# Layer-norm factors applied after the products, and quantising steps moved from GpSimd to VectorE

## The chip, the cores and the metric

One Trainium2 chip, eight cores. Every core runs the same program on one half of the 256 tokens of one of the four batches; it works out both halves as long as a stage needs all tokens, and its own 128 tokens from then on. Nothing is exchanged between cores. The metric is the device time in microseconds of the slowest core, the median over runs. Engines are called as in the profile: PE is TensorE, DVE is VectorE, ACT is ScalarE, POOL is GpSimd, SP is SyncE (here it only issues DMAs).

## The reference

A block of eight residual layers on x (4, 256, 256), each of the form `x = x + tanh(g) * f(layernorm(x))`:

```
s0  state space layer (16 states, scan over 256 tokens) on the context
s1  mixture of experts (8 experts, top 2) and a shared expert
s2  smooth-quantised int8 expert pair
s3  ternary SwiGLU, one scale per matrix
s4+sa  cross attention, 16 heads, RMS-normed q and k
s5  BitNet SwiGLU: rows quantised to int8, silu(gate) * up, rms_norm * ln_weight, quantised again, down
s6  attention over features: out = x_norm @ softmax(q k^T)
s7  SwiGLU with group-ternary weights (groups of 64), RMS norm, down
```

Layer norm is `(x - mean) / sqrt(var + 1e-5)` per row, without gain. The group-ternary weight is `w + (clip(round(w/scale), -1, 1) * scale - w)` in bf16, and the two roundings of the subtraction and the addition are part of what is computed.

## The kernel before

The program is written with explicit engines and semaphores. `sig(key, label)` counts a semaphore up when an instruction ends, `at(key, label)` waits for it. Each engine's instructions come from generators, one per stage (`s0` to `s7`, `attention`) or per side task (`keys`, `values`, `ternary`, `group_ternary`, `casts`, `copy7`), and each generator yields a start time before a piece of work. `interleave` merges them by these times: the table `T`, shifted by `SHIFT` for each engine and task, with a few steps (`GS`, `G7`, `C7` and others). The times only set the order of the instructions in each engine's queue; an engine then goes through its queue in order and waits at each semaphore. `WARM` is the number of matmuls on a zero tile that TensorE does at nine places before it has real work.

From the end of s2 on, a core has its residual rows in `xo` (128 tokens x 256). Each stage begins with `own_ln`: DVE takes statistics of `xo` (BN_STATS, BN_AGGR), adds 1e-5 (`lnv`), POOL raises to the power -0.5 (`ln`, L438), and DVE writes `hO = (xo - mean) * rstd` (L1369). TensorE transposes `hO` into the bank `Z0`, ACT copies it out (`hTO`, or `hTh` and the remainder `hTl` as two fp32r parts in s3 and s7), and the products follow.

In s5 the row maximum of `hO` gives the int8 scale; the row goes through rounding (`hr5`, `hq5`), a bf16 transpose and four chunks of gate and up products. For each chunk ACT takes the Silu (L855), DVE multiplies with the up half (L1810, `hs5`), ACT sums the squares (L862), POOL multiplies by the norm weights `lnw` (L516). DVE takes maxima of the weighted product (L1819), POOL the power of the mean square (L519), and after a few scalar steps DVE quantises in two halves (L1831, L1832) for the transposes and the down product.

The side task `group_ternary` prepares the three bf16 matrices `q7g`, `q7u`, `q7d` (128 x 2048) of s7. ACT takes Abs and Sign of a matrix (L598, L604); for each quarter of 512 columns TensorE takes group means, DVE does a maximum (L1421) and a threshold (L1424), and POOL does four steps: sign times scale (L542), times threshold (L545), minus w (L548), plus w (L551). They share the buffer `tmpb[2]`, so ACT's Abs of the next matrix waits for the last quarter of the one before. ACT then copies each matrix to fp32r (`copy7`, L612), and s7 needs the last copy.

## Time and profile before

| | |
|---|---|
| runs | 268.31, 270.23, 269.87 us; median 269.87 |
| profiled execution | 268.2 us, of which the span of the slowest core is 266.1 us |
| spans of the eight cores | 263.1 to 266.1 us |
| PE busy | 190.9 us (72%) |
| DVE busy | 170.5 us (64%) |
| ACT busy | 142.1 us (53%) |
| POOL busy | 120.7 us (45%) |
| mean granted TensorE clock | 0.861 to 0.877 of full speed |

In a timeline row the columns are: start in us, length in us (of the whole group where several instructions are merged, whose number stands behind the x), engine, line, operation, output and inputs, shapes, and in brackets the idle time before it with what ended it. Buffer numbers are left out, so `bk` is any PSUM bank and `ar` any tile of the shared region `ar` (in s5 `hs5`, `hr5` and `hq5`). A row of DVE digits on the page gives the busy share of 40 equal slices, in tenths; a slice is 6.65 us here.

### The profile page before, as it was taken

How to read it: one execution, taken by the hardware profiler on the slowest of the kernel's cores; microseconds unless marked ns; L12 is line 12 of the kernel's file. 1: busy time of each engine (PE TensorE's matmuls, PEld its weight loads, DVE VectorE, ACT ScalarE, POOL GpSimd, SP SyncE). 2: the span in 40 equal slices, each digit the busy share in tenths (PEclk: the TensorE clock that was granted, in tenths of full speed). 3: DMA queues.
4: the chain of work that ended last, by engine and by line, in shares of the span. 5: the costliest groups of instructions: out<-in, count | busy, mean ns of one | idle time of the engine just before them, and what ended most of it. 6: DMA issues, size and time to landing. Idle time of an engine off the chain costs nothing.

```text
span 266.1 us, 2889 instructions; the slowest of 8 cores (263.1 to 266.1 us)
## 1 busy us (share of the span) xinstructions
PE 190.9 (72%) x905; PEld 130.7 (49%) x905; DVE 170.5 (64%) x370; ACT 142.1 (53%) x267; POOL 120.7 (45%) x137
## 2 busy tenths in 40 slices
PE   8199277774799999942485779999899975006674
PEld 3044132222688788832342358379689952003273
DVE  4569699998855333359988985225687548427433
ACT  8476847787748681224044555685375284601152
POOL 5010748740100425754947331036858846990800
PEclk9856869999559999995569999999999999555998
DMA  7999800005994356000300000000460000000000
GB/s 162 319 317 354 302 4 4 0 0 166 278 319 141 92 170 246 30 1 2 132 26 0 1 0 2 0 0 2 150 245 2 0 0 0 1 0 2 0 0 20
DMA packets 4782, 23.23 MB, mean 87 GB/s; under 512 B 536, under 2 KB 672, under 8 KB 3104
## 3 DMA queue, kind: packets, MB, share of 16 engines
q1 hardware_dynamic: 4768, 23.06, 27.1%
q8 instruction: 7, 0.11, 0.2%
q14 instruction: 7, 0.06, 0.1%
HBM read 22.93 MB, written 0.13 MB: 87 GB/s over the span
## 4 chain that ended last, share of the span: by engine, by line
PE 39%; DVE 27%; POOL 13%; issue 12%; ACT 4%; DMA 3%; SPq 1%; POOLq 0%; DVEq 0%; ACTq 0%
PE bk L884 36%; DVE ssm L1522 4%; DVE ssm L1527 3%; DMA kT<-in_q3u 3%; POOL tmpb L548 2%; POOL tmpb L545 2%; POOL q7d L551 2%; POOL tmpb L542 2%; ACT tmpb L583 2%; DVE ssk L1433 2%; DVE ringT L1438 1%; POOL lnbuf L438 1%; PE bk L1260 1%; DVE q5d L1397 1%; POOL rk L530 1%
## 5 line engine op out<-in xcount | busy, mean ns | idle before, releaser
L456 POOL TENSOR_TENSOR ssm<-ssm 128x512 f32<-128x512 f32 x16 | 20.9, 1316 | 21.6 <-ACT ssm L713 21.6
L884 PE MATMUL bk<-hAT,ringT 128*128 128x256 f32 x112 | 30.3, 421 | 0.0
L884 PEld LDWEIGHTS bk<-hAT,ringT 128*128 128x128 f32 x112 | 23.7, 214 | 3.7
L470 POOL TENSOR_TENSOR ar<-t,ar 128x256 f32<-128x256 f32 x11 | 8.9, 813 | 31.8 <-ACT ar L745 20.6
L1545 DVE TENSOR_TENSOR t<-th,bk 128x256 f32<-128x256 f32 x19 | 8.0, 420 | 23.6 <-ACT th L753 23.6
L884 PE MATMUL bk<-ringT,ar 128*128 128x256 f32 x88 | 22.4, 380 | 0.1
L1522 DVE TENSOR_TENSOR_SCAN ssm<-bk,ssm 128x512 f32<-128x512 f32 x16 | 19.4, 1213 | 1.5 <-POOL ssm L456 1.5
L884 PE MATMUL bk<-busy 128*128 128x512 bf16 x64 | 19.3, 454 | 1.2 <-DVE busy L1349 1.2
L884 PE MATMUL bk<-ssm,ident 128*128 128x512 f32 x34 | 18.9, 651 | 1.6 <-DVE ssm L1527 1.6
L884 PE MATMUL bk<-ar,hAT 96*128 96x512 bf16 (+1 forms) x24 | 8.2, 414 | 15.9 <-DVE ssm L1527 10.6
L438 POOL TENSOR_TENSOR lnbuf<-lnbuf,mhalf 128x1 f32<-128x1 f32 (+1 forms) x8 | 4.9, 612 | 31.0 <-DVE lnbuf L1363 31.0
L705 ACT ACTIVATE bk<-ssm,nega 128x255 f32<-128x255 f32 x32 | 13.9, 467 | 7.0 <-DVE ssm L1522 6.4
L753 ACT ACTIVATE th<-bk 128x256 f32<-128x256 f32 x18 | 6.9, 384 | 19.5 <-PE bk L884 19.4
L884 PE MATMUL bk<-stage,lead 128*128 128x512 f32 x32 | 17.0, 645 | 0.0
L884 PEld LDWEIGHTS bk<-ringT,ar 128*128 128x128 f32 x88 | 15.8, 190 | 2.5 <-POOL ar L470 0.5
L884 PEld LDWEIGHTS bk<-ar,hAT 96*128 96x128 bf16 (+1 forms) x24 | 3.3, 179 | 25.6 <-DVE ssm L1527 19.6
L542 POOL TENSOR_TENSOR tmpb<-tmpb 128x512 bf16<-128x512 bf16 x8 | 9.2, 1153 | 13.8 <-ACT tmpb L604 8.3
L884 PEld LDWEIGHTS bk<-busy 128*128 128x128 bf16 x64 | 7.1, 115 | 11.7 <-issue 6.3
L1322 PE MATMUL bk<-identb,ar 128*128 128x128 bf16 x8 | 1.2, 306 | 16.0 <-DVE ar L1832 16.0
L530 POOL TENSOR_TENSOR rk<-ssk,mhalf 128x4 f32<-128x4 f32 x8 | 8.3, 1036 | 8.9 <-DVE ssk L1435 8.6
L828 ACT ACTIVATE ar<-bk,nb,rq 128x256 f32<-128x256 f32 x16 | 8.9, 561 | 3.8 <-DVE nb L1762 3.4
L1527 DVE TENSOR_TENSOR ssm<-ssm,bk 128x512 f32<-128x512 f32 x16 | 10.5, 660 | 0.0
(304 smaller groups left out, 538.3 us busy)
## 6 DMA issues: line engine op xcount, KB each, us to landing
ringT<-in_w SPq DMA_DIRECT2D x14, 384.0 KB, 4.7
ssm<-in_wq SPq DMA_DIRECT2D x1, 2048.0 KB, 13.6
ringT<-in_wo SPq DMA_DIRECT2D x1, 2048.0 KB, 10.2
kT<-in_q3u SPq DMA_DIRECT2D x1, 1024.0 KB, 8.1
stage<-in_q7g SPq DMA_DIRECT2D x1, 1024.0 KB, 10.7
stage<-in_q7u SPq DMA_DIRECT2D x1, 1024.0 KB, 13.4
kT<-in_q3g SPq DMA_DIRECT2D x1, 1024.0 KB, 16.6
val<-in_q3d SPq DMA_DIRECT2D x1, 1024.0 KB, 20.0
```

The costliest lines, as they stand in the source:

```text
L438: g.tensor_tensor(lnr[:, 0:n], lnv[:, 0:n], mhalf[:, 0:n], ALU.pow).then_inc(*sig(f"{k}.pool", "lnr"))
L456: g.tensor_tensor(two(ssm_u[:, n % NU, :]), bcs[:, n % NB, :].unsqueeze(1).broadcast_to([P, 2, S]), sdu[:, :, :], ALU.mult).then_inc(*sig( ...
L470: g.tensor_tensor(ac[:, p % 3, :], t2[:, p % 3, :], wb[:, c, :], ALU.mult).then_inc(*sig("s1.pool", "act", p))
L530: g.tensor_tensor(rk[:, c], ssk[:, c], mhalf[:, 0:4], ALU.pow).then_inc(*sig("kp.pool", "rk", n))
L542: g.tensor_tensor(sg, sc, sg, ALU.mult).then_inc(*sig(K, "ss", n, j))
L705: i = s.activation(halves(DA[n % 2])[:, e, 1:], sdl[:, e, 1:], ACT.Exp, scale=nega[:, e, n:n + 1])
L753: s.activation(th[:, c % 2, :], ring[c % len(ring)][:, 0:S], ACT.Silu, scale=scale).then_inc(*sig(f"{k}.act", "th", c))
L828: s.activation(pm4[:, j % 3, h, :], half(SCB[j % 3], h), ACT.Exp, bias=nb4[:, c], scale=rq[:, 1, c], accum_out=den4[:, c]).then_inc(*sig(" ...
L884: return t_.matmul(dst, lhsT, rhs, start=start, stop=stop, skip_group_check=True)
L1522: v.tensor_tensor_scan(row, DA[n % 2][:, :], row, 0.0, ALU.mult, ALU.add).then_inc(*sig(K, "scan", n))
L1527: v.tensor_tensor(row, row, half(BC[m % NB], 1).unsqueeze(1).broadcast_to([P, 2, S]), ALU.mult).then_inc(*sig(K, "hc", m))
L1545: v.tensor_tensor(out2, th[:, c % 2, :], bank[:, S:], ALU.mult).then_inc(*sig(K, "t2", c))
```

## The change

1. `own_ln` for s3, s4, s5 and s7 only centres: `hO = xo - mean`, without waiting for POOL. The factor comes later: in s3 and s7 as the scale of the Silu and in the residual's factor, in s4 the RMS norm of q takes it up by a changed epsilon (POOL does no power there), in s5 the int8 scale is taken against the standard deviation (POOL now takes the power +0.5, of `lnv` and of the mean square). In s6 the rows are not centred at all ahead of the transposes, which read `xo`; a term `mean * rstd * g` is taken from `xo` before the residual.
2. In s5 the products with `lnw` go from POOL to DVE, chunk by chunk beside the maxima; POOL keeps the two powers. The scalar steps are ordered anew: fewer before the second quantisation, more behind the first and behind the second.
3. The last two group-ternary steps (`rounded`) go from POOL to DVE, for all 12 quarters.
4. `T`, `SHIFT`, the steps and `WARM` have new numbers, so that many instructions of side tasks stand elsewhere in their queues.

The core of the diff:

```diff
-WARM = dict(start=9, conv=9, dt=3, soft=10, hT=3, own=7, gu5=0, quant5=0, six=2, dn7=0)
+WARM = dict(start=11, conv=10, dt=2, soft=10, hT=3, own=9, gu5=0, quant5=0, six=1, dn7=0)
...
             def s5():
-                yield T["s5"] + 1
-                ln("s5")
-                for c in range(4):
-                    yield T["s5"] + 7.6 + 1.5 * c + 3
-
-                    pool.wait_ge(*at("s5.act", "sq", c))
-                    if c == 0:
-                        pool.wait_ge(dma_sem("lnw"), 16)
-                    part = hs5[:, c * S:c * S + S]
-                    g.tensor_tensor(part, part, lnw[:, c * S:c * S + S], ALU.mult).then_inc(*sig("s5.pool", "v", c))
+                yield T["s5"] + 1.2
+                pool.wait_ge(*at("s5.dve", "lnv"))
+                g.tensor_tensor(LN["s5"][3][:, 0:1], LN["s5"][2][:, 0:1], phalf[:, 0:1], ALU.pow).then_inc(*sig("s5.pool", "lnr"))
                 yield T["s5"] + 17.2
                 pool.wait_ge(*at("s5.dve", "ms"))
-                g.tensor_tensor(v5[:, 20:21], v5[:, 18:19], mhalf[:, 0:1], ALU.pow).then_inc(*sig("s5.pool", "r"))
+                g.tensor_tensor(v5[:, 20:21], v5[:, 18:19], phalf[:, 0:1], ALU.pow).then_inc(*sig("s5.pool", "r"))
...
-                        yield t + 0.4 + GS * 3
-                        pool.wait_ge(*at(K, "q", n, j))
-                        g.tensor_tensor(m1, m1, w, ALU.subtract).then_inc(*sig(K, "d", n, j))
-                        yield t + 0.4 + GS * 4
-                        pool.wait_ge(*at(K, "d", n, j))
-                        g.tensor_tensor(w, w, m1, ALU.add).then_inc(*sig(K, "q7", n, j))
...
-                sc = wmean[:, 0:1] if k == "s3" else 1.0
+                sc = c6v[:, 0:1] if k == "s3" else LN[k][3][:, 0:1]
...
-                pe.wait_ge(*at(f"{k}.dve", "h", 0))
+                pe.wait_ge(*(at("s5.dve", "x") if k == "s6" else at(f"{k}.dve", "h", 0)))
+                src = xo if k == "s6" else hO
...
             def own_ln(k, before):
+
+                K = f"{k}.dve"
+                lnst, lnmv, lnv, _ = LN[k]
                 yield T[k]
-                ln_stats(k, [xo[:, :]], at(*before))
+                dve.wait_ge(*at(*before))
+                v.bn_stats(lnst[:, 0, :], xo[:, :]).then_inc(*sig(K, "bn", 0))
+                dve.wait_ge(*at(K, "bn", 0))
+                v.bn_aggr(lnmv[:, 0, :], lnst[:, 0, :]).then_inc(*sig(K, "ag", 0))
+                dve.wait_ge(*at(K, "ag", 0))
+                if k != "s6":
+                    v.tensor_scalar(hO[:, :], xo[:, :], lnmv[:, 0, 0:1], None, ALU.subtract).then_inc(*sig(K, "h", 0))
+                v.tensor_scalar(lnv[:, 0:1], lnmv[:, 0:1, 1], 1e-5, None, ALU.add).then_inc(*sig(K, "lnv"))
                 yield T[k] + 2
-                ln_apply(k, [xo[:, :]], [hO[:, :]])
...
+            def rounded(n, j):
+                K = "g7.dve"
+                m1, w = [b[:, 512 * j:512 * j + 512] for b in (tmpb[2], q7b[n])]
+                dve.wait_ge(*at("g7.pool", "q", n, j))
+                v.tensor_tensor(m1, m1, w, ALU.subtract).then_inc(*sig(K, "d", n, j))
+                dve.wait_ge(*at(K, "d", n, j))
+                v.tensor_tensor(w, w, m1, ALU.add).then_inc(*sig(K, "q7", n, j))
...
-                for n in range(4):
-                    yield t + 7.6 + 1.5 * n + 1.2
-                    bank = WRK[n % 2]
-                    dve.wait_ge(*at("s5.act", "th", n))
-                    v.tensor_tensor(hs5[:, n * S:n * S + S], th[:, n % 2, :], bank[:, S:], ALU.mult).then_inc(*sig(K, "hc", n))
+                for n in range(5):
+                    if n:
+                        m = n - 1
+                        yield t + 7.6 + 1.5 * m + 2.4
+                        part = hs5[:, m * S:m * S + S]
+                        dve.wait_ge(*at("s5.act", "sq", m))
+                        if m == 0:
+                            dve.wait_ge(dma_sem("lnw"), 16)
+                        v.tensor_tensor(part, part, lnw[:, m * S:m * S + S], ALU.mult).then_inc(*sig(K, "v", m))
+                        dve.wait_ge(*at(K, "v", m))
+                        v.tensor_reduce(c(44 + m), part, AXX, ALU.max, apply_absolute_value=True).then_inc(*sig(K, "vp", m))
+                    if n < 4:
+                        yield t + 7.6 + 1.5 * n + 1.2
+                        bank = WRK[n % 2]
+                        dve.wait_ge(*at("s5.act", "th", n))
+                        v.tensor_tensor(hs5[:, n * S:n * S + S], th[:, n % 2, :], bank[:, S:], ALU.mult).then_inc(*sig(K, "hc", n))
...
             def s6():
                 yield from own_ln("s6", ("s5.dve", "x"))
+                dve.wait_ge(*at("s6.pool", "lnr"))
+                v.tensor_scalar(c6v[:, 4:5], LN["s6"][3][:, 0:1], tg[:, 3:4], None, ALU.mult).then_inc(*sig("s6.dve", "f"))
+                dve.wait_ge(*at("s6.dve", "f"))
+                v.tensor_scalar(c6v[:, 5:6], c6v[:, 4:5], LN["s6"][1][:, 0, 0:1], None, ALU.mult).then_inc(*sig("s6.dve", "mf"))
+                dve.wait_ge(*at("s6.dve", "mf"))
+                dve.wait_ge(*at("s6.pe", "hT"))
+                v.tensor_scalar(xo[:, :], xo[:, :], c6v[:, 5:6], None, ALU.subtract).then_inc(*sig("s6.dve", "xm"))
                 yield T["s6"] + 5
+                dve.wait_ge(*at("s6.dve", "xm"))
                 dve.wait_ge(*at("s6.pe", "dn"))
-                residual("s6", AR[:, 0:D], tg[:, 3:4])
+                residual("s6", AR[:, 0:D], c6v[:, 4:5])
```

Where the instructions stand. First DVE's queue in s5, from the last step of the first quantisation's factors to the last gate product. The rows `tmpb<-bk` and `tmpb<-tmpb` are the mean and threshold steps of q7d's quarters, `ar<-th,bk` is a gate product. Before:

```order
L1805 TENSOR_SCALAR v<-v,wmean 128x1
L1421 TENSOR_SCALAR tmpb<-bk 128x512
L1424 SCALAR_TENSOR_TENSOR tmpb<-tmpb 128x512
L1810 TENSOR_TENSOR ar<-th,bk 128x256
L1421 TENSOR_SCALAR tmpb<-bk 128x512
L1424 SCALAR_TENSOR_TENSOR tmpb<-tmpb 128x512
L1810 TENSOR_TENSOR ar<-th,bk 128x256 x3
```

After (`ar<-ar,stage` is the product with `lnw`):

```order
L1831 TENSOR_SCALAR v<-v,wmean 128x1
L1832 TENSOR_SCALAR v<-v 128x1
L1833 RECIPROCAL v<-v 128x1
L1834 TENSOR_SCALAR v<-v 128x1
L1426 TENSOR_SCALAR tmpb<-bk 128x512
L1429 SCALAR_TENSOR_TENSOR tmpb<-tmpb 128x512
L1426 TENSOR_SCALAR tmpb<-bk 128x512
L1850 TENSOR_TENSOR ar<-th,bk 128x256
L1429 SCALAR_TENSOR_TENSOR tmpb<-tmpb 128x512
L1843 TENSOR_TENSOR ar<-ar,stage 128x256
L1845 TENSOR_REDUCE v<-ar 128x1
L1850 TENSOR_TENSOR ar<-th,bk 128x256
```

More scalar steps and a second mean step stand ahead of the first gate product, and each chunk's weight product and maximum stand between two gate products.

Next POOL's queue in the same stage, up to the power of the mean square (`v<-v`). Before:

```order
L548 TENSOR_TENSOR tmpb<-tmpb,q7d 128x512
L516 TENSOR_TENSOR ar<-ar,stage 128x256
L551 TENSOR_TENSOR q7d<-q7d,tmpb 128x512
L516 TENSOR_TENSOR ar<-ar,stage 128x256
L542 TENSOR_TENSOR tmpb<-tmpb 128x512
L516 TENSOR_TENSOR ar<-ar,stage 128x256
L545 TENSOR_TENSOR tmpb<-tmpb 128x512
L516 TENSOR_TENSOR ar<-ar,stage 128x256
L548 TENSOR_TENSOR tmpb<-tmpb,q7d 128x512
L551 TENSOR_TENSOR q7d<-q7d,tmpb 128x512
L519 TENSOR_TENSOR v<-v,mhalf 128x1
```

After:

```order
L509 TENSOR_TENSOR lnbuf<-lnbuf,phalf 128x1
L535 TENSOR_TENSOR tmpb<-tmpb 128x512
L538 TENSOR_TENSOR tmpb<-tmpb 128x512
L535 TENSOR_TENSOR tmpb<-tmpb 128x512
L538 TENSOR_TENSOR tmpb<-tmpb 128x512
L535 TENSOR_TENSOR tmpb<-tmpb 128x512
L538 TENSOR_TENSOR tmpb<-tmpb 128x512
L512 TENSOR_TENSOR v<-v,phalf 128x1
```

Three quarters' two steps are left ahead of the power, where there were three quarters' four steps and four weight products.

Last ACT's queue at the beginning of s1, with the router's exponential (`w1a,s1v`) and the Silu of the expert chunks (`th<-bk`). Before:

```order
L566 ACT_TABLE_LOAD
L753 ACTIVATE th<-bk 128x256 x2
L566 ACT_TABLE_LOAD
L726 ACTIVATE w1a,s1v<-lg,s1v 128x8 x2
L566 ACT_TABLE_LOAD
L753 ACTIVATE th<-bk 128x256
```

After:

```order
L553 ACT_TABLE_LOAD
L740 ACTIVATE th<-bk 128x256 x3
L553 ACT_TABLE_LOAD
L713 ACTIVATE w1a,s1v<-lg,s1v 128x8 x2
L553 ACT_TABLE_LOAD
L740 ACTIVATE th<-bk 128x256 x2
```

The exponential stands behind the third Silu and not behind the second.

## Rows read from the trace of the kernel before

**Rows 1.** The page: its head, and DVE's busy tenths in 40 slices.

```profile
span 266.1 us, 2889 instructions; the slowest of 8 cores (263.1 to 266.1 us)
...
DVE  4569699998855333359988985225687548427433
```

**Rows 2.** The chain in order of time: start, length, engine and line.

```profile
239.27 0.52 POOL v L519
```

**Rows 3.** Timeline of POOL in the fifth stage.

```profile
223.05 1.15 POOL L545 TENSOR_TENSOR tmpb<-tmpb 128x512 bf16<-128x512 bf16 x1
224.28 1.48 POOL L548 TENSOR_TENSOR tmpb<-tmpb,q7d 128x512 bf16<-128x512 bf16 x1
...
230.85 0.72 POOL L516 TENSOR_TENSOR ar<-ar,stage 128x256 f32<-128x256 f32 x1
```

**Rows 4.** Timeline of DVE in the fifth stage.

```profile
215.86 0.48 DVE L1381 SCALAR_TENSOR_TENSOR xo<-bk,tg,xo 128x256 f32<-128x256 f32 x1 [3.69 <-PE bk L884]
...
217.89 0.41 DVE L1369 TENSOR_SCALAR hO<-xo,lnbuf 128x256 f32<-128x256 f32 x1 [0.67 <-POOL lnbuf L438]
...
219.81 0.29 DVE L1802 TENSOR_SCALAR ar<-ar 128x256 bf16<-128x256 f32 x1
...
222.08 0.42 DVE L1810 TENSOR_TENSOR ar<-th,bk 128x256 f32<-128x256 f32 x1 [0.41 <-ACT th L855]
...
223.14 1.60 DVE L1424 SCALAR_TENSOR_TENSOR tmpb<-tmpb 128x512 bf16<-128x512 bf16 x1
...
229.06 0.15 DVE L1816 TENSOR_SCALAR v<-v 128x1 f32<-128x1 f32 x1
...
239.89 0.21 DVE L1824 TENSOR_SCALAR v<-v 128x1 f32<-128x1 f32 x1 [2.32 <-POOL v L519]
...
242.34 0.43 DVE L1832 TENSOR_SCALAR ar<-ar 128x512 bf16<-128x512 f32 x1
...
245.19 0.48 DVE L1381 SCALAR_TENSOR_TENSOR xo<-bk,v,xo 128x256 f32<-128x256 f32 x1 [0.74 <-PE bk L884]
```

**Rows 5.** Timeline of PE in the expert stage.

```profile
84.31 1.89 PE L884 MATMUL bk<-hAT,ringT 128*128 128x256 f32 x8
...
87.15 0.39 PE L884 MATMUL bk<-w3T,esel 72*128 72x256 bf16 x2 [0.47 <-ACT w3T L730]
```

**Rows 6.** Timeline of DVE at the start: two operations of 512 columns.

```profile
22.66 0.69 DVE L1495 TENSOR_TENSOR ssm<-ssm 128x512 f32<-128x512 f32 x1
...
25.96 0.28 DVE L1511 COPY ar<-ar 32x512 bf16<-32x512 bf16 x1
```

**Rows 7.** Timeline of ACT in the fifth to the seventh stage.

```profile
215.83 1.91 ACT L598 ACTIVATE tmpb<-q7d 128x2048 bf16<-128x2048 bf16 x1
...
220.49 0.39 ACT L846 ACTIVATE ar<-bk 128x256 bf16<-128x256 bf16 x1 [0.95 <-PE bk L1298]
...
227.16 1.89 ACT L612 ACTIVATE w<-q7g 128x2048 fp32r<-128x2048 bf16 x1
...
252.00 1.91 ACT L612 ACTIVATE w<-q7d 128x2048 fp32r<-128x2048 bf16 x1 [2.66 <-POOL q7d L551]
```

**Rows 8.** Timeline of PE from the fifth to the seventh stage.

```profile
244.94 2.54 PE L884 MATMUL bk<-busy 128*128 128x512 bf16 x7
248.49 0.44 PE L1042 MATMUL bk<-ident,hO 128*128 128x128 f32 x2 [1.01 <-DVE hO L1369]
...
254.69 0.39 PE L884 MATMUL bk<-w,hTh 128*128 128x256 f32 x1 [1.21 <-DVE hTl L1708]
```

**Rows 9.** Timeline of ACT in the expert stage: the router's table load.

```profile
79.48 1.28 ACT L566 ACT_TABLE_LOAD   x1
```

**Rows 10.** Timeline of DVE in the expert stage: the last routing step.

```profile
84.52 0.17 DVE L1592 TENSOR_TENSOR w<-w1a,w 128x16 bf16<-128x16 f32 x1
```

**Rows 11.** Timeline of DVE in the third stage.

```profile
122.39 1.11 DVE L1655 TENSOR_SCALAR v<-v 128x2 f32<-128x2 f32 x1
```

**Rows 12.** Timeline of PE at the start: the warm-up behind `dt`.

```profile
15.85 1.46 PE L884 MATMUL bk<-busy 128*128 128x512 bf16 x3
```

114 lines of the change are left out of this document (68 added, 46 removed).

## The prediction

> **What bounds the kernel now.** I read the page first. The span is 266.1 us and no engine is full over it: the digits of VectorE (DVE) stand at 8 and 9 only around 120 to 155 us and near 193 [rows 1]. So every stretch has its own limit, and I went on to the chain that ended last, in order of time. From 222 to 240 us nearly all of its pieces are POOL's, and the last of them is POOL's power at 239.27 [rows 2]. The timelines of that stretch, the fifth stage, tell why. POOL goes through four group-ternary steps of 1.15 us per quarter of the weight matrix q7d, and the products with the norm weights (L516) and the power (L519) stand in the same queue behind them [rows 2, 3]. VectorE has its sum of squares ready at 229.06 and can use the power only at 239.89 [rows 4]: almost 11 us. That is the stretch that the change is made for. Three others matter: the expert stage, where TensorE is nearly dense (a chunk of gate and up reads 1.89 us and the next instruction starts 1.72 us behind its start; it stands still 0.47 us before the routing weights) [rows 5], the third stage, where VectorE is dense [rows 1], and the hand-over to the last stage.
>
> I count times in the fifth stage from R = 215.86, the start of the attention's residual on VectorE. Before, the last quantised piece starts at 242.34, R + 26.48, and ends at R + 26.91 [rows 4]; I call this end V.
>
> **The new prices.** VectorE gets 24 bf16 additions of 128x512 (two per quarter, three matrices). The trace has no such row. From above they cost what the f32 one with both inputs in SBUF costs, 0.69 us; from below what a bf16 copy of 512 columns costs, 0.28 [rows 6]. I take 0.42, between them, what a 256-column f32 product takes [rows 4]: two bf16 elements then go in the time of one f32, as the short copy speaks for. The Trainium skill, "VectorE: DVE Perf Modes", section on the perf-mode tier table, says that a tensor_tensor on bf16 in SBUF runs at twice the f32 rate; by it each would be an estimated 0.42 too, and no row here shows one.
>
> The second price is the collision. VectorE's threshold step at 223.14 takes 1.60 us where it otherwise takes 0.69. POOL's step of 223.05 ends at 224.20, and VectorE's ends 0.54 later; POOL's next one, issued at 224.28, then takes 1.48 instead of 1.15 [rows 3, 4]. So the two hold each other off, for whole instructions. The new additions read two SBUF tensors just as that step does, and I charge them like it: each that is issued while POOL is in a 1.15 us step waits for its end, and costs POOL up to 0.4. The Trainium skill, "SBUF — State Buffer", section on who interferes with whom, calls this an exclusive lock that covers VectorE instructions with two SBUF inputs; the trace agrees with its 1.60. It speaks against the change: work moved off POOL still meets POOL.
>
> **Term 1, the fifth stage: -4.2 us.** The residual (0.48) is now followed by the two additions of q7u's last quarter, so the statistics start at R + 1.20 and not R + 0.52. The row centring no longer waits for POOL's power: the idle 0.67 before L1369 goes, and the maximum is taken meanwhile [rows 4]. Both cancel; the int8 row is started at R + 3.97, before at 219.81, R + 3.95. ScalarE's Abs of q7d waits for those additions: it starts at R + 1.33, not at 215.83, and with the Sign behind it (1.9 each) the copy L846 comes at R + 4.95, not R + 4.63 [rows 7]. On VectorE five more scalar steps of 0.15 to 0.2 us and one mean step of 0.68 now stand ahead of the first gate product, so it starts at R + 7.2 where it was at 222.08, R + 6.2. From there each of four chunks is a chain over two engines: product 0.42, Square and its sum 0.6 on ScalarE, weight product 0.42, maximum 0.42. Two of the weight products fall on a POOL step and lose about 1 us each, and ScalarE's 1.9 us weight copy (as at 227.16) now stands before the last Square but ends about when that is ready [rows 7]. The last maximum ends at R + 17.1. One rounding pair (0.4 + 0.4, held about 1.4 by POOL) and the sums bring the mean square to R + 19.6, POOL's power ends at R + 20.2, and VectorE goes on at R + 20.3, before at 239.89, R + 24.0: -3.75. From there to the first quantising step it has three scalar steps, not five: -0.45. V moves from R + 26.9 to R + 22.7.
>
> **Term 2, the sixth and the start of the seventh stage: -0.2.** After V VectorE has 3.3 us of steps (three scalars, mean, threshold, four additions) ahead of the residual, which stood at 245.19, V + 2.42 [rows 4]; now V + 3.35. But the transposes wait for TensorE's warm-up too: seven end at 244.94 + 2.54 = V + 4.7, nine end at about V + 5.1 (two more of 0.21), and xo is there at V + 3.9. They start at V + 5.2, before at 248.49, V + 5.7, since nothing is left to centre. The residual of stage six starts at V + 7.2. The last rounding pair waits for POOL's last step until V + 8.0, so q7d's copy to fp32r (1.9 us, before at 252.00 [rows 7]) ends at V + 10.8, and the first matmul of the last stage stands at V + 11.6; before it was at 254.69, V + 11.9 [rows 8]: -0.3. The Silu with a factor per row costs 0.1 more once at the end.
>
> **Term 3, the expert stage: +1.3.** The table of start times puts the router's exponential behind the third Silu on ScalarE; the table load was at 79.48, behind the second [rows 9]. The third chunk is done about 81 (84.31 less a chunk of 1.72 and two down products of about half that), so the load starts at 81.4. VectorE's last routing step stood 5.2 us behind the load, ending at 84.7 [rows 9, 10]; now it ends at 86.7. TensorE has ended its fifth chunk at 84.31 + 1.72 = 86.03 [rows 5] and waits 0.7. Then it does the spread of the weights only behind the sixth chunk and directly ahead of a down product that needs them through a ScalarE copy (about 0.6) and a POOL product (0.7): another 1.3. Together 2.0 against 0.47 before, less one group mean of 0.22 that leaves this stage.
>
> **Term 4, the third stage: +0.5.** VectorE gets four rounding pairs (3.4 us) and one more threshold step (0.7) here. It loses collisions: the step of 122.39 takes 1.11 us although it is of two columns, a loss of 0.9 [rows 11]; with four or five such stretched ones between 120 and 140 us, and half the POOL steps, I take 3 us back as an estimate. What is left, 4.1 - 3 = 1.1, is partly beside waits for TensorE in this stage; I charge half.
>
> **Small terms.** The start loses one warm-up matmul of three that take 1.46 and stand before a matmul on the path: -0.4 [rows 12]. The fourth stage gains 0.1; ahead of the attention two warm-ups more and a later first Square: +0.3. Within the attention the four pairs on VectorE stand beside dense TensorE work with two buffers: 0; without that cover up to 3.4.
>
> **The sum**: -4.2 - 0.2 + 1.3 + 0.5 - 0.4 - 0.1 + 0.3 = -2.8 us. The profiled execution took 268.2 us (266.1 in the span), 1.7 below the median of 269.87. It gives 265.4 for such an execution, and 267.1 against the median; I say 267.0.
>
> **Rivals.** (a) The collisions in the fifth stage don't happen or are short. Then VectorE goes on at about R + 18, term 1 is -6.5 and the time 264.7. For it: after its second quarter POOL waits for VectorE. Against: POOL's two steps of the first quarter come out just where the first weight product stands. (b) The gain is cancelled: the additions cost 0.69. On the path stand two at the stage's start, two before the power, two ahead of q7d's copy and eight in the third stage: 14 x 0.27 = 3.8, so 270.9, same. For it: every two-tensor row of 512 columns takes 0.68 or more. Against: the copy of 0.28. (c) Slower: the third stage. VectorE is dense there and POOL still has eight steps and its powers of 1 us. If each of the eight additions is held by one, at 0.6 on average, it is +4.8 more and the time 271.9; it decides from +2.8, that is from five of them held. Against: POOL often waits for VectorE there.
>
> **How the numbers follow.** The forecast (265.5 to 268.5) 0.42, (a) and gains like it 0.22, (b) 0.20, (c) 0.16. About 1% (2.7 us) is what a measurement of this kernel tells from no change. The forecast's centre is at that border, so half of it counts as faster: 0.21 + 0.22, and a little of (b) for cheap additions: 0.45. Slower takes nearly half of (c) and the worst of (b): 0.15. Same has 0.40. The range of 8 in 10 goes from 263.5 to 270.8.
>
> **What would show it.** Right: the power L512 ends about 20 us behind the attention's residual; the new additions at L1409 and L1411 read 0.4 us, and above 1 us where POOL is busy; TensorE has two waits of together 2 us after the fifth and sixth chunk; the first matmul of the last stage is 11 to 12 us behind V. Wrong: the additions at 0.69, a power still behind a queue of POOL steps, or a third stage longer by 3 us.

## The result, and the profile after

| | before | after |
|---|---|---|
| first comparison, 4 runs each: median | 269.09 us | 271.56 us |
| its ratio, with the 95% interval | | 1.011 [1.006, 1.017] |
| the same two kernels again, 12 runs of after: median | 268.09 us | 268.63 us |
| its ratio | | 1.003 [1.001, 1.005] |
| profiled execution, its span | 268.2, 266.1 us | 272.57, 270.9 us |

The first comparison is the result on record: slower by 1.1%, where 267.0 us and a range of 263.5 to 270.8 were forecast. In some executions the cores of one die run at a lower clock and take longer, and as two of the four of after in the first comparison were such, its ratio rests on the other two. The second comparison, made because the cores disagreed, puts the loss at 0.3%. The view of the cores says why the two can differ (span and mean granted clock of each):

```profile
core 3: 263.3 us, clock 0.880
core 4: 267.8 us, clock 0.846
core 5: 270.9 us, clock 0.832
```

The cores run one program on data of one shape, and 7.6 us lie between two of them; before, it was 3 (263.1 to 266.1, [rows 1]). A longer span goes with a lower TensorE clock. The metric takes the slowest core. The page of after, core 5; the last row is the granted clock in tenths, 40 slices of 6.77 us:

```profile
span 270.9 us, 2923 instructions; the slowest of 8 cores (263.3 to 270.9 us)
PE 205.4 (76%) x914; PEld 139.1 (51%) x914; DVE 179.4 (66%) x408; ACT 142.6 (53%) x267; POOL 88.4 (33%) x108
PEclk9958659999588889995557799999779999755979
```

POOL fell from 120.7 to 88.4 us and DVE rose from 170.5 to 179.4. A clock fall is a stretch in which the granted clock is 1.2 GHz (0.50 in a row) and not 2.4 GHz (1.00). Core 3 has the fewest of them, so the steps are read there. The fifth stage on DVE, with R = 217.00 (answers to [rows 4]):

```profile
217.00 0.48 DVE L1378 SCALAR_TENSOR_TENSOR xo<-bk,tg,xo 128x256 f32<-128x256 f32 x1 [2.98 <-PE bk L871]
217.40 0.41 DVE L1409 TENSOR_TENSOR tmpb<-tmpb,q7u 128x512 bf16<-128x512 bf16 x1
217.85 0.42 DVE L1411 TENSOR_TENSOR q7u<-q7u,tmpb 128x512 bf16<-128x512 bf16 x1
218.19 0.42 DVE L1368 BATCH_NORM_STATS2 lnbuf<-xo 128x6 f32<-128x256 f32 x1
...
225.64 1.37 DVE L1843 TENSOR_TENSOR ar<-ar,stage 128x256 f32<-128x256 f32 x1
...
228.37 1.16 DVE L1843 TENSOR_TENSOR ar<-ar,stage 128x256 f32<-128x256 f32 x1 [0.58 <-ACT t L849]
...
230.89 0.43 DVE L1843 TENSOR_TENSOR ar<-ar,stage 128x256 f32<-128x256 f32 x1 [0.58 <-ACT t L849]
...
233.79 0.42 DVE L1845 TENSOR_REDUCE v<-ar 128x1 f32<-128x256 f32 x1
...
235.09 1.25 DVE L1411 TENSOR_TENSOR q7d<-q7d,tmpb 128x512 bf16<-128x512 bf16 x1
237.39 0.27 DVE L1861 TENSOR_SCALAR v<-v 128x1 f32<-128x1 f32 x1 [0.67 <-DVE v L1857]
...
239.46 0.43 DVE L1867 TENSOR_SCALAR ar<-ar 128x512 bf16<-128x512 f32 x1
...
243.48 0.48 DVE L1378 SCALAR_TENSOR_TENSOR xo<-bk,v,xo 128x256 f32<-128x256 f32 x1
```

POOL's power, ACT's copy of q7d and TensorE's first matmul of the last stage (answers to [rows 2, 7, 8]), core 3, a view each:

```profile
236.73 0.56 POOL L512 TENSOR_TENSOR v<-v,phalf 128x1 f32<-128x1 f32 x1 [0.68 <-DVE v L1857]
```

```profile
248.75 1.91 ACT L599 ACTIVATE w<-q7d 128x2048 fp32r<-128x2048 bf16 x1 [3.46 <-DVE q7d L1411]
```

```profile
251.45 0.39 PE L871 MATMUL bk<-w,hTh 128*128 128x256 f32 x1 [1.29 <-DVE hTl L1727]
```

The power ends at R + 20.29, VectorE goes on at R + 20.39, V is R + 22.89. So the fifth stage came as forecast and the time did not. This table has the parts of the program, as mean over the cores of one profiled execution. The scan part goes from the start to the last scan step, each other part from there or from the residual before it to its own residual; "attention" is s4 and sa, from the residual of s3 to that of the cross attention:

```
us                       scan   expert   s2     s3   attention   s5   s6+s7
                         part   stage
before                  57.7    60.6   34.0   13.0    49.2    29.3   18.3
after                   57.9    62.6   34.8   12.8    52.1    26.5   17.4
after_again             57.7    61.0   34.8   12.8    52.8    26.5   17.6
```

What s5 to s7 gain (-3.7 and -3.6) the attention takes back (+2.9 and +3.6), with about 0.9 in s2 and 0.4 to 2.0 in the expert stage. The timeline of TensorE at the start of the attention, before and then after, core 3 each:

```profile
187.85 1.02 PE L884 MATMUL bk<-ones,ar 128*128 128x1 f32 x8
189.28 2.83 PE L884 MATMUL bk<-kT,ssm 128*128 128x256 f32 x12 [0.41 <-DVE rq L1749]
193.15 1.13 PE L884 MATMUL bk<-kT,ssm 128*128 128x256 f32 x4 [1.03 <-ACT ar L828]
```

```profile
188.40 1.02 PE L871 MATMUL bk<-ones,ar 128*128 128x1 f32 x8 [0.92 <-DVE rq L1772]
189.89 1.97 PE L871 MATMUL bk<-kT,ssm 128*128 128x256 f32 x8 [0.47 <-DVE rq L1772]
...
196.49 0.66 PE L1248 MATMUL bk<-ident,ar 128*128 128x128 f32 x4 [0.53 <-POOL ar L504]
```

The residual of s3 stands at 166.88 before and 165.91 after. The scores (`kT,ssm`) start 22.40 and 23.98 us behind it, and a new wait of 0.92 us stands ahead of them. It is for the third RMS factor (`rq`), which stands on VectorE behind the mean and the threshold step of a quarter of q7u. It stood behind them before as well; what is new is that the mean step itself waits, for TensorE's group product, which now stands one group of products later in TensorE's queue. VectorE in after, core 3:

```profile
186.23 0.69 DVE L1426 TENSOR_SCALAR tmpb<-bk 128x512 bf16<-128x512 f32 x1 [0.59 <-PE bk L871]
```

Two warm-up matmuls more ahead of the stage (`own`) add 0.4 us. The whole attention takes 48.98 us on this core before and 51.09 after. On other cores it takes more. The same stretch, 188 to 200 us of after, on cores 3, 4 and 5 (busy time of each engine, then the granted clock):

```profile
188.00:200.00 12.00, 10.23 (x60) 8.19 (x61) 9.43 (x25) 6.02 (x21) 8.92 (x13) 1.00 0.73 218
...
188.00:200.00 12.00, 10.56 (x60) 9.03 (x61) 7.65 (x21) 5.30 (x18) 6.16 (x7) 0.86 0.61 218
...
188.00:200.00 12.00, 10.61 (x53) 8.98 (x54) 6.21 (x16) 4.78 (x14) 6.04 (x7) 0.72 0.52 172
```

Clock 1.00, 0.86 and 0.72 (a mean of 2.4 and 1.2 GHz) go with an attention of 51.09, 51.91 and 53.26 us: one stretch at 1.2 GHz costs 0.8, two cost 2.2. Core 5's `kT,ssm` x8 reads 3.75 us (not shown) where core 3's reads 1.97.

### The profile page after: what moved, and what is told of

The parts are those of the page before. It is cut to its first block and busy times, and to the rows that moved or that the text cites. A ratio compares the mean times of both kernels' runs of the same rounds, so it can differ in the third digit from the quotient of the medians.

```text
span 270.9 us, 2923 instructions; the slowest of 8 cores (263.3 to 270.9 us)
## 1 busy us (share of the span) xinstructions
PE 205.4 (76%) x914; PEld 139.1 (51%) x914; DVE 179.4 (66%) x408; ACT 142.6 (53%) x267; POOL 88.4 (33%) x108
## 5 line engine op out<-in xcount | busy, mean ns | idle before, releaser
L871 PE MATMUL bk<-ringT,ar 128*128 128x256 f32 x88 | 23.3, 392 | 1.4 <-POOL ar L472 1.3
L871 PE MATMUL bk<-busy 128*128 128x512 bf16 x73 | 21.1, 442 | 1.2 <-DVE busy L1337 1.2
L871 PE MATMUL bk<-ssm,ident 128*128 128x512 f32 x34 | 19.5, 667 | 1.6 <-DVE ssm L1538 1.6
L535 POOL TENSOR_TENSOR tmpb<-tmpb 128x512 bf16<-128x512 bf16 x8 | 9.4, 1179 | 29.3 <-DVE tmpb L1429 29.3
L871 PE MATMUL bk<-stage,lead 128*128 128x512 f32 x32 | 18.9, 704 | 0.0
L871 PEld LDWEIGHTS bk<-ar,hAT 96*128 96x128 bf16 (+1 forms) x24 | 3.3, 179 | 25.3 <-DVE ssm L1538 18.8
L871 PEld LDWEIGHTS bk<-busy 128*128 128x128 bf16 x73 | 8.0, 112 | 12.5 <-issue 6.0
L740 ACT ACTIVATE th<-bk 128x256 f32<-128x256 f32 x14 | 5.4, 384 | 15.8 <-PE bk L871 15.8
L1426 DVE TENSOR_SCALAR tmpb<-bk 128x512 bf16<-128x512 f32 x8 | 5.5, 684 | 9.3 <-PE bk L871 9.2
L440 POOL TENSOR_TENSOR lnbuf<-lnbuf,mhalf 128x2 f32<-128x2 f32 (+1 forms) x6 | 3.8, 629 | 24.0 <-DVE lnbuf L1351 13.3
```

What stands on the lines that cost most here:

```text
L535: g.tensor_tensor(sg, sc, sg, ALU.mult).then_inc(*sig(K, "ss", n, j))
L740: s.activation(th[:, c % 2, :], ring[c % len(ring)][:, 0:S], ACT.Silu, scale=scale).then_inc(*sig(f"{k}.act", "th", c))
L871: return t_.matmul(dst, lhsT, rhs, start=start, stop=stop, skip_group_check=True)
L1426: v.tensor_scalar(sc, (AT if n else AR)[:, :], 1e-8, None, ALU.max).then_inc(*sig(K, "sc", n, j))
```

## The experiments

My theory after this was: the loss is (1) a later start of the scores, (2) clock falls on TensorE behind its new pauses there, (3) side work on VectorE ahead of the attention's last copy. Rivals: the new additions as such, the collisions, the warm-up numbers, the router's place. A pair in brackets is the 95% interval of the ratio to before. Stage times are means over the cores of the profiled execution unless a core is named. The expected times of the runs up to `filled_pauses` were set against 271.6 us for the changed kernel; it took 268.6 when it was run again, so they lie some 3 us too high, and the stages decide.

**Code and numbers apart.** `old_code_new_numbers` is the kernel before with part 4's numbers; `new_code_front_numbers` is parts 1 to 3 with the numbers of before for nearly everything ahead of s5, and after's from there.

```diff
-T = dict(s0=-8.06, st=42.63, sx=79.71, h1=79.66, wb=93.88, s1=86.25, s2=109.5,
+T = dict(s0=-8.17, st=28.78, sx=65.96, h1=66.0, wb=81.72, s1=72.13, s2=97.26,
```

> The kernel before, with nothing changed but the table of start times, the shifts, the steps and the warm-up counts, which are those of the changed kernel (part 4 of the change alone). Theory A (the new order loses, the new computation gains): the 8 router products stand ahead of the first expert chunk and the exponential behind the third Silu, so the expert stage is 1 to 2 us longer on the slow cores; the fourth RMS step of q stands behind a mean step of the side task, TensorE waits some 0.9 us for it, the table load of the softmax comes 1.2 us later behind the residual of the fourth stage (16.6 us, before 15.3), and some cores show new stretches at the lower clock around 145 and 193 us; nothing is gained in the fifth stage (29.3 us from residual to residual); 271 to 274 us. Rival B (the four added group-ternary pairs and threshold steps on VectorE are what delays the attention and starves TensorE): 268.5 to 270 us, since VectorE has none of them here.

Measured 285.96 us as the median of four, 278.21 at the lowest and 279.98 in the profiled one, against 268.18: slower by 3.7% at the least, more than either theory said. All eight cores have a clock fall in the attention (55.1 us), with none of the new additions there. But s5 takes 26.9 us, where the expectation had 29.3: the order alone takes 2.4 us off that stage, and s6 and s7 take 22.0, 3.7 more.

> The changed kernel's computation (parts 1 to 3), with the numbers of the kernel before for everything ahead of the fifth stage and for the side tasks; only the fifth to seventh stage keep the changed kernel's numbers, moved by 8.3 so that they follow. The instructions ahead of the fifth stage then stand almost as before, with the roundings added on VectorE. Theory A: expert stage (61.9 us from the last scan step to xo on most cores), score start and attention as before, no new stretches of low clock; fifth stage 26.5 to 27.5 us from residual to residual, sixth and seventh together 17.1 us; 264.5 to 266.5 us, a ratio to before of 0.985 to 0.99. Rival B (the roundings on VectorE cause the losses wherever they stand): third stage and attention are longer and the low clock appears at 145 and 190 us as in the changed kernel; 268.5 to 271 us.

Measured 267.89, 0.998 [0.995, 1.001]. The attention takes 48.99 on all cores and s2 32.8 (before 34.0), but s3 14.3, and s6 and s7 20.7: the last stage waits, since q7d is late. The time lies between the two theories. In this order only one of q7u's four rounding pairs stands on VectorE ahead of the attention's last probability copy. So the attention can be as short as before with the new code; what the additions cost where q7d is ready in time is read from `combined` below.

**Part 3 undone.** `round_pool`: the two roundings back on POOL, in after.

```diff
+                        yield t + 0.4 + GS * 3
+                        pool.wait_ge(*at(K, "q", n, j))
+                        g.tensor_tensor(m1, m1, w, ALU.subtract).then_inc(*sig(K, "d", n, j))
...
-                        if j > 1:
-                            yield tp_g7u(n, j) + 0.8 + G7D
-                            rounded(n, j - 2)
```

> The changed kernel with part 3 alone undone: the last two group-ternary steps of all 12 quarters are on GpSimd again, at their old places in the queue (steps of 1.9); all numbers are those of the changed kernel. Theory A: the expert stage and the attention stay as long as in the changed kernel (score table load 16.5 us behind the residual), the fifth stage loses 1 to 3 us of its gain because the power of the mean square stands behind GpSimd's steps again; 272 to 275 us. Rival B: the third stage and the attention recover what they lost (2 us and more on the slow cores) and the fifth stage loses 2, so 268 to 271 us.

Measured 278.15, 1.038 [1.030, 1.046]; attention 54.8, s5 25.3, s6 and s7 22.3. Taking the additions off VectorE does not bring the attention back in this order. Nor does it lengthen s5: POOL's power ends 20.28 us behind the residual (core 3), as in after, since only ten of the twelve steps of three quarters stand ahead of it. The rest come behind it, q7d is late, and s6 and s7 pay.

**Parts alone**, on the kernel before: `weight_products_only` (part 2), `roundings_only` (part 3), `norms_and_products` (parts 1 and 2, with after's numbers from s5 on).

> The kernel before with part 2 alone, in its plainest form: the four products with the norm weights go from GpSimd to VectorE, chunk by chunk, each followed by its maximum; norms, roundings, scalar steps and all numbers stay as before. Theory A (the fifth stage's gain came from taking these products out of GpSimd's queue): from residual to residual it falls from 29.3 to 27 to 28.3 us, all other stages stay; 266.5 to 268 us against 268.2. Rival F (the gain came from the roundings and the late norm): GpSimd's four group-ternary steps per quarter still stand ahead of its power, so 29 us or more, 268 to 269 us.

Measured 267.71, 0.999 [0.996, 1.001]; s5 29.2 (before 29.3), as rival F said. Part 2 brings 0.1 us: the products had been waiting behind POOL's steps, and so does the power.

> The kernel before with part 3 alone: the last two group-ternary steps of all 12 quarters on VectorE, norms, weight products on GpSimd and all numbers as before. Theory A (what frees GpSimd's power in the fifth stage is part 3): from residual to residual 27 to 28.3 us in the fifth stage instead of 29.3, third stage 32.6 to 32.9 us instead of 33.9; 266 to 267.5 us. Rival F2 (it needs the late norm and the shorter scalar chain): 29 us or more, 268 to 269 us.

Measured 267.58, 0.999 [0.997, 1.001]; s5 25.0, so -4.4 with part 3 alone, s2 32.7 (-1.2); attention 51.7 and s6 and s7 20.8, so +2.5 each. The stages missed the expectation, which had the attention unchanged.

> Parts 1 and 2 without part 3: norms applied late, products with the norm weights on VectorE, all four group-ternary steps on GpSimd, and the kernel before's numbers (the fifth and sixth stage's own instructions with the new ones). It stands beside the run with the front's numbers, which has the roundings on VectorE as well. Theory A (what frees the fifth stage is part 3, since the power of the mean square stands behind GpSimd's four steps a quarter): 28.5 to 29.3 us from residual to residual in the fifth stage, third stage 33.8 us again (32.8 with the roundings on VectorE), 266.5 to 268 us. Rival F2 (the late norm and the shorter scalar chain bring the gain): fifth stage 27.5 us or less, 265 to 266.5 us.

Measured 273.78, 1.021 [1.018, 1.023], 6 us above what was expected; s5 28.6, s6 and s7 24.2, and TensorE waits ahead of the last stage (core 6):

```profile
259.05 0.58 PE L870 MATMUL bk<-w,hTh 128*128 128x256 f32 x1 [5.77 <-DVE hTl L1720]
```

This run and `new_code_front_numbers` differ in part 3 and in some shifts of s3 (13.1 and 14.3 us): 273.78 and 267.89 us. How long s5 takes depends on how many POOL steps stand ahead of the power, and steps that only move behind it make q7d late. So s5 to s7 have to be read together: 47.6 us before, 47.5 with part 2 alone, 47.6 with part 3 undone (`round_pool`), 45.8 with part 3 alone, 43.9 and 44.1 in after. Part 3 is worth 1.8 us there by itself and 3.7 in the new order.

**One number at a time, on after.** `warm_before` has the old `WARM`:

```diff
-WARM = dict(start=11, conv=10, dt=2, soft=10, hT=3, own=9, gu5=0, quant5=0, six=1, dn7=0)
+WARM = dict(start=9, conv=9, dt=3, soft=10, hT=3, own=7, gu5=0, quant5=0, six=2, dn7=0)
```

> The changed kernel with the warm-up counts of the kernel before (start 9, conv 9, dt 3, own 7, six 2) and nothing else. Theory A (and B): the counts stand beside waits, the start moves by at most 0.4 us and the clock's falls stay where they are; 271 to 272 us. Rival C (the warm-up counts decide when the clock falls on which core, by how they shift the phases): the low clock leaves 145 to 153 us or 193 to 197 us on the slow cores, and the time is 268.5 to 270 us.

Measured 269.78, 1.007 [1.004, 1.009]. The falls stay (attention 51.9 to 53.3 on all cores) and s7 has one on every core, so the warm-up numbers are not what makes after slow. The time up to the first scan step is 29.56 us, after's 29.13 (before: 29.14). That fits the 0.4 of the warm-up, but does not show it: the other runs with after's counts have 29.0 to 29.6.

`router_order_back` puts the router's exponential behind the second Silu:

```diff
-s7=233.32, ... r1=69.78; "pe.routing": -1.72, "act.routing": 0.27, "dve.routing": -0.73
+s7=233.32, ... r1=69.52; "pe.routing": -0.68, "act.routing": -0.22, "dve.routing": -1.6
```

> The changed kernel with the router alone put back to its old places: one chunk ahead of the router products on TensorE, the exponential behind the second Silu on ScalarE, the logits' steps one product earlier on VectorE. Theory A (the expert stage is longer because the routing weights come late): TensorE's waits of 0.4 and 1.3 us behind the fifth and sixth chunk go or shrink below 0.5 us together, the granted clock no longer reads 0.81 between 84 and 100 us, and from the last scan step to xo it is 61 us or less on the slow cores (63.7 in the changed kernel); 269.5 to 271 us. Rival D (the stage is bound elsewhere, and the clock of 0.81 there is a thing of the chip): the waits move to the following chunks, the span to xo stays above 62.5 us on some cores, 271.5 us.

Measured 267.47, 0.998 [0.996, 1.000]; expert stage 59.7 on average (61.0 in `after_again`), so 1.3 us come back. But of the two waits only the first went. Core 3 of after, then core 2 of this run:

```profile
84.59 0.33 PE L1051 MATMUL bk<-identb,w 128*72 128x128 bf16 x2 [0.42 <-DVE w L1603]
...
89.85 1.13 PE L871 MATMUL bk<-ringT,ar 128*128 128x256 f32 x4 [1.33 <-POOL ar L472]
```

```profile
86.90 1.13 PE L863 MATMUL bk<-ringT,ar 128*128 128x256 f32 x4 [1.33 <-POOL ar L464]
```

The expectation, both waits below 0.5 us together, missed. The other half of the gain lies ahead of the first down product, which stands 20.3 us behind the last scan step in `after_again` at best and 19.5 here: the eight narrow router products (`small,hAT`) are again behind the first expert chunk.

`mean_step_after_rms` moves the mean step of q7u's second quarter behind the factors:

```diff
-        tp_g7u = lambda n, j: tp_g7(n) + 3.6 + G7 * j
+        tp_g7u = lambda n, j: tp_g7(n) + 3.6 + G7 * j + 3.0 * ((n, j) == (1, 1))
```

> The changed kernel with one side step moved: mean, threshold and the group product of the second quarter of the second matrix stand behind the fourth RMS step of q, not ahead of the third. Theory A: TensorE no longer waits 0.92 us for the third RMS step, the first scores start 22.5 to 23 us behind the fourth stage's residual (24.0 in the changed kernel, 22.4 before), and the low clock of 189 to 197 us leaves some of the cores; 269.5 to 271 us. Rival E (scores wait for GpSimd's powers anyway): the scores start at 23.7 or later and the time is 271 to 272 us.

Measured 268.57, 1.003 [1.001, 1.005]; attention 51.15 to 51.8. The scores start 0.9 us earlier, and on a core without a fall nothing is won (51.15, after 51.09); five cores still have a fall. TensorE waits a little further on, for POOL's scaling of the first probabilities, 1.31 us where after has 0.53. Core 1:

```profile
198.83 0.66 PE L1248 MATMUL bk<-ident,ar 128*128 128x128 f32 x4 [1.31 <-POOL ar L504]
```

This instruction stands 30.6 us behind the residual of s3 in both. Cause (1) is thus no more than the first of two waits in a row.

`both_moved` has both, `both_moved_old_warm` the old `WARM` besides:

> The changed kernel with both the router put back to its old places and the mean step of the second matrix's second quarter moved behind the fourth RMS step of q. Theory A (the two orders are separate losses, and the fifth to seventh stage keep their gain): expert stage 61.8 us or less from the last scan step to xo, scores 22.8 us behind the fourth stage's residual, fifth stage 26.5 us; 265 to 267 us, under either move alone (267.5 and 268.6). Rival H (each gain is mostly luck with the phase of the clock, so they don't add): 267.5 to 269 us.

Measured 267.9, 0.999 [0.996, 1.001], and in the other

> As the run with both moves, with the kernel before's warm-up counts as well (own 7 and not 9, start 9 and not 11, six 2 and not 1). Theory A: two matmuls of 0.21 us less ahead of the fourth stage's transposes, 0.2 less in the sixth; nothing else: within 0.7 us of the run with both moves. Rival C (the counts shift which core loses its clock): 1 us or more away from it.

268.22, 1.000 [0.998, 1.001]. The moves don't add up, as rival H said. Each core's attention is 51.15 or 51.83, the second with one clock fall.

`combined` has the front numbers of before, with the roundings of q7u and q7d (`G7D` 0.6) and of s3 placed anew:

> Parts 1 to 3, with the kernel before's numbers for everything ahead of the fifth stage as in the run with the front's numbers, but the roundings of the second and third matrix 2 us earlier in VectorE's queue (three pairs ahead of the attention's residual, three of the third matrix ahead of the sixth stage, as in the changed kernel), and the third layer's stage shifts as before. Theory A: expert stage and attention as before, the third layer 12.8 us (14.3 in the run with the front's numbers), fifth stage 26.5 us, sixth and seventh together 17.1 to 18.4 us (20.7 there), so 2.5 to 4 us less than that run: 264 to 266 us, ratio 0.98 to 0.99. If new stretches of low clock come from the shorter stages instead: 266.5 to 268 us.

Measured 267.28, 0.997 [0.995, 0.999]; attention 52.0, s6 and s7 17.6. The expectation, attention as before, missed. Beside `new_code_front_numbers` (49.0 and 20.7), from which it differs in `G7D` for q7u and q7d and in the shifts of s3, the roundings of q7u and q7d stand earlier: three pairs of q7u ahead of the last probability copy and not one. What brings q7d in time for s7 costs the attention: 1.8 us on core 7, the one without a fall (50.83 against 48.99), where TensorE waits for the copy behind two pairs that POOL holds up:

```profile
213.47 1.16 PE L863 MATMUL bk<-ar,val 128*128 128x128 f32 x8 [1.41 <-DVE ar L1793]
```

`roundings_only` has the same wait and 50.77 us on its core without a fall. Seven cores of each run have a fall at the start of the attention, and none of `new_code_front_numbers`.

**The clock by itself.** `filled_pauses` is after with matmuls on the zero tile, which change no result, in the two pauses ahead of the scores:

```diff
                         pe.wait_ge(*at("s4.act", "sq", m))
+                        if m == 3:
+                            for _ in range(4):
+                                mm(OP[:, :], busy[:, 0:P], busy[:, :])
...
                         yield t_sa(j)
+                        if j == 0:
+                            for _ in range(2):
+                                mm(OP[:, :], busy[:, 0:P], busy[:, :])
```

> The changed kernel with nothing moved, but with matmuls on the zero tile in TensorE's two pauses at the start of the attention: four ahead of the last group of the RMS sums, two ahead of the first scores. They change no result. Theory A (the granted clock falls there because TensorE stands still 0.92 and 0.47 us): the scores start as late as in the changed kernel (24.0 us behind the residual), but the low clock of 189 to 197 us leaves most cores, and the attention ends 1 to 2 us earlier on them: 269 to 270.5 us. Rival G (the clock falls there for another reason): low clock as before, 271 to 272 us.

Measured 268.35, 1.000 [0.998, 1.003]. The attention takes 50.99 to 51.02 on all eight cores, and this stretch reads on each of them a clock of 1.00:

```profile
186.00:204.00 18.00, 17.09 (x103) 13.40 (x103) 14.24 (x35) 9.11 (x30) 11.48 (x17) 1.00 0.39 146
```

Nothing else was changed, so cause (2) is shown: a core loses 0.9 or 2.2 us by it. In the five runs that have these pauses filled, none of the 40 cores is at 1.2 GHz there. The time itself moved little (268.35, and 268.63 for after in another session; the intervals overlap).

> The changed kernel itself, once more, beside the two below. Theory A (its loss is real and comes from pauses of TensorE): 270 to 272 us, ratio to before 1.008 to 1.014. Rival H (its first four runs were unlucky in the phase of the clock): 268 to 269.5 us, ratio 1.000 to 1.005.

Measured as in the first table, as rival H said. All eight cores had one or two falls there (attention 51.9 or 53.26).

`router_back_filled` joins it with the router's old place, and `tail_filled` fills the pauses ahead of s7 too:

```diff
+                if k == "s7":
+                    for _ in range(4):
+                        mm(PT[:, :], busy[:, 0:P], busy[:, :])
...
+                        if c == 0 and k == "s7":
+                            for _ in range(5):
+                                mm(PT[:, :], busy[:, 0:P], busy[:, :])
```

> The changed kernel with the router put back, and the two pauses at the attention's start filled with matmuls on the zero tile (four and two). Theory A (two separate losses): expert stage 61.8 us or less, attention 51.0 us from the fourth stage's residual to its own on all cores, no low clock of 187 to 197 us; 265.5 to 267 us. Rival H (whichever fall of the clock comes next takes their place): 267.3 to 268.5 us, with the slowest cores those that fall at 141 to 151 and at 250 to 259 us.

Measured 267.59, 0.997 [0.995, 1.000]: no better than the router's old place alone (267.47), as rival H said.

> As the run before it, and nine more matmuls on the zero tile: four ahead of the seventh stage's transposes, five between them and its first product, where TensorE stands still 1.3 and 1.3 us. Theory A (the fall at 250 to 259 us is made by those pauses and costs 1.3 us on the cores that have it): the seventh stage takes 9.1 us from its first product to its residual on every core (10.4 on the slow ones without it), 264.5 to 266 us. Rival I (the fall goes back to the long low stretch of the fifth stage and only ends there): unchanged within 0.5 us of the run without the nine.

Measured 266.21 (265.92 to 266.45), **0.993 [0.990, 0.995]**: faster than both kernels, by 0.7% and 0.9%. The nine matmuls are worth 1.4 us. From its first matmul to the end s7 takes 9.1 us on every core, where it was 10.4 on those with a fall there.

> As tail_filled (266.2 us), but the mean step of the second matrix's second quarter stands behind the fourth RMS step of q, and two matmuls instead of four fill the pause ahead of the last RMS group. Theory A (that step's place costs TensorE's 0.92 us and the later scores): scores 22.8 to 23.1 us behind the fourth stage's residual instead of 24.0, attention 50.0 us instead of 51.0 on all cores; 265.2 us, 264.7 to 265.7. Rival J (the attention's own chain over VectorE absorbs it): 266.2 us as tail_filled, attention 50.8 us or more.

Measured 266.74, 0.994 [0.992, 0.997], no better, as rival J said: attention 51.43 on all cores.

**Cause (3).** `pairs_behind` is `tail_filled` with two rounding pairs moved from ahead of the attention's last probability copy to behind its residual:

```diff
-                            yield tp_g7u(n, j) + 0.8 + G7D
+                            yield tp_g7u(n, j) + 0.8 + G7D + 1.2 * ((n, j) == (1, 3))
```

> The kernel of tail_filled with one thing moved: the two rounding pairs of q7u that stand on VectorE ahead of the attention's last probability copy (0.49, 1.26, 0.41 and 0.42 us there) stand behind the attention's residual instead, with the third pair that is there already. Theory (those pairs are the third part of what the attention lost: TensorE's last products wait 1.4 us for the copy behind them): the copy stands right behind its predecessor, the wait goes, and attention from the residual of the fourth stage takes 49.5 to 49.7 us on every core (tail_filled: 51.0). The fifth stage pays for it, since the statistics of its norm wait for two more pairs of 0.84 us: 28.1 us (26.5). The sum stays, 266.2 us, ratio 0.99. Rival (the pairs only fill a time in which VectorE waits for TensorE anyway, and the attention's last part is bounded by the exponentials on ScalarE): attention stays at 51.0, the fifth stage still takes 28.1, and the time is 267.9, ratio 1.0.

Measured 271.16, 1.010 [1.006, 1.014]. VectorE on core 1, which kept its clock:

```profile
210.69 0.69 DVE L1805 COPY ar<-bk 128x512 f32<-128x512 f32 x1 [1.50 <-PE bk L1252]
215.07 0.48 DVE L1382 SCALAR_TENSOR_TENSOR xo<-bk,tg,xo 128x256 f32<-128x256 f32 x1 [3.69 <-PE bk L863]
```

The copy comes 0.9 us earlier, measured from the one before it, and the residual 0.2: the attention takes 50.82 us, not 51.02. In this order cause (3) is worth 0.2 us: TensorE has other products to do in the meantime, and no wait for the copy in `tail_filled` either. The wait of 1.4 us that I had read is that of `combined` and `roundings_only`, where TensorE comes for the copy 1.6 us sooner. In after the copy ends 48.1 us behind the residual of s3, just as TensorE gets there. So the late start and the pairs hide each other. The fifth stage pays 1.8 us for the moved pairs, as both sides expected. And cores 2 to 7 ran at a clock between the two levels from 193 us on. Core 1 and core 2, 200 to 215 us:

```profile
200.00:215.00 15.00, 15.00 (x104) 13.73 (x103) 6.48 (x14) 6.88 (x19) 5.90 (x10) 1.00 0.01 1
...
200.00:215.00 15.00, 15.00 (x87) 13.43 (x86) 6.82 (x17) 5.40 (x17) 6.34 (x11) 0.81 0.00 1
```

Their attention takes 54.85 us. So the 271.16 us say nothing of the pairs. The run was made on another chip than `tail_filled`, and there the kernel before had such cores too: in 6 of its 14 executions a pair of cores had a mean clock of 0.82 to 0.83, the others 0.86 or more. Whether this version draws it more often is open.

## Why the prediction was wrong

**The reading of the page: one slip, without effect.** VectorE's digits stand at 8 and 9 from about 20 to 70 us too, in the scan part, which the change leaves as it was (57.7 and 57.9 us).

**The new prices: right.** The additions read 0.41 to 0.42 alone and 0.92 and 1.25 where POOL was busy. The perf-mode tier table of the Trainium skill's "VectorE: DVE Perf Modes", by which 0.42 had been estimated, agrees. Rival (b), 0.69, did not occur.

**Term 1, the fifth stage: right in its working, 0.2 off at its end.** Statistics at R + 1.19 (forecast 1.20), last maximum at R + 17.21 (17.1), power at R + 20.29 (20.2), two weight products held by POOL (1.37 and 1.16) and two not. V is R + 22.89 against 22.7, before 26.9: -4.0. But the parts of the change do not share in it alike: part 2 alone is worth 0.1, and the power comes early once fewer POOL steps stand ahead of it, which part 3 does without making q7d late. Rival (a) did not occur.

**Term 2: right.** Residual at V + 3.59 (3.35), transposes at V + 4.61 (5.2), s6's residual at V + 6.86 (7.2), first matmul of s7 at V + 11.56 (11.6). From there to the last residual s7 takes 9.1 us and not 8.8, +0.3 where +0.1 was said.

**Term 3: right as a sum, beside two parts that it did not have.** TensorE waits 0.42 behind the fifth chunk and 1.33 behind the sixth, 1.75 against 0.47: +1.28, where +1.3 was said, though the two parts were put at 0.7 and 1.3. From the first down product to the last it is +1.5. The router products' place ahead of the first chunk costs another 0.7, and behind the last down product the stage is 0.8 shorter (4.0, before 4.9). That the whole came out at +1.4 on the best cores is luck in part. The stage took 58.8 us on the best core of before, 60.2 on that of `after_again` and 58.7 with the router's place undone. The mean hides it, +0.4, since 61.9 stands on four cores of before, whose stretch at 1.2 GHz at the start of this stage lasts 13.7 us and not 6.8.

**Term 4, the third stage: on an undisturbed core 34.0 us, +0.1 where +0.5 was said.** But +0.9 on average, since five cores of one execution and four of the other have stretches at 1.2 GHz behind 138 us that before had on none (34.4 to 36.1 us). What draws them was not tested. On core 5 the clock reads 0.68 between 141 and 153 us, on core 3 1.00. Rival (c) did not occur: the eight additions in s2 (with the numbers of before) even gain 1.2 us, as `new_code_front_numbers` and `roundings_only` show.

**Small terms: here it failed.** The step was "Within the attention the four pairs on VectorE stand beside dense TensorE work with two buffers: 0; without that cover up to 3.4", with "+0.3" ahead of it. What the runs showed in its place, for the attention's +2.9 to +3.6:

- +2.1 on a core without a fall. TensorE waits 0.92, 0.47, 0.28 and 0.53 us where it waited 0.41 and 1.03, +0.8; with the slow resumption behind each wait and smaller ones it is +1.7, and the two warm-ups are +0.4 (the sum's +0.3). The waits come from steps of the side task and of the scaling, which the new numbers put elsewhere. I had counted only the new instructions as a cost, and not looked at where the old ones went.
- +0.8 to +1.5 on average from stretches at 1.2 GHz behind those pauses, which go when the pauses are filled. The sum had no term for the clock at all, though in before two cores already had such a stretch there (attention 49.8).
- the pairs were not 0 either. With the late start they cost 0.2 (`pairs_behind`); without it 1.8 (`combined` beside `new_code_front_numbers`), since the last probability copy stands behind two of them, which POOL holds to 1.26 and 1.37 us, and TensorE waits 1.41 for it. The condition "beside dense TensorE work with two buffers" did not cover that copy. In after the late start hides this, so taking away only one of the two brings little.

Of the start's -0.4 nothing is seen (29.1 us in both); whether the start's new order took it again is not shown.

**From the parts to the time.** The sum of -2.8 us was made on one core. With what was measured on cores without extra falls it is -4.1 (s5 to s7) + 1.4 (expert stage) + 2.1 (attention) - 0.2 (s3) = -0.8. Core 3 of after does end at 263.3, but so did the best core of before, at 263.1; the rest is the falls. Rival (c) had named 271.9 us, close to the first measurement, but by a third stage 4.8 us longer, which did not occur: a hit by luck. In the first comparison after's profiled execution also had cores 4 to 7 at a clock of 0.81 from 84 to 100 us, which the second one does not show; core 5's expert stage is 1.9 us longer than core 3's. Core 5:

```profile
84.00:100.00 16.00, 14.38 (x64) 11.42 (x63) 4.07 (x15) 8.23 (x17) 3.48 (x5) 0.82 0.33 100
```

With 0.3% from 12 runs the change is close to neutral, and slower rather than faster.

## What to carry to other kernels

When a change comes with a new order, compare the waits of the densest engine in every stage, not only where instructions were added, and ask of each new pause of TensorE whether its clock falls behind it. Look at the spans of all the cores: where they differ by 7 us, the time is set by which core draws the falls, and four runs then mislead. Matmuls on a zero tile in such pauses, together with the router's old place, made the kernel 0.9% faster than the changed one and 0.7% faster than before; the router's place alone had brought the ratio from 1.003 to 0.998, and two of the pauses alone to 1.000. A wait that was only moved made room for the next one, and two delays on different engines can hide each other: an experiment that takes away one of them then shows nothing.
